# One-core attention and feed-forward block: reordering of the token stage and of the passage from attention to feed-forward

## The diff under test

Token stage: the third group of latents comes ahead of the first key transposes, with VectorE's `low_x(2)` ahead of `scale_keys(0)`; the third turned latents come ahead of the first projection. The second unit is projected ahead of the first scores instead of in step 0, its rotation on GpSimd stands in the preamble, and its queries are transposed in step 1 instead of 3. The third unit is projected in step 3 instead of 2, and the last key group is turned in step 2 instead of 1.

Passage to the feed-forward part: in the last steps VectorE no longer converts weights; all four conversions stand behind the loop. The first output's high half is taken one step sooner, its low half two steps sooner. The last unit's sums are taken, and inverted, after the loop over the outputs. The first three outputs of the second chunk are split (high on ScalarE, low on VectorE instead of GpSimd) ahead of the first layer norm's variances. The shift of the two first norms is made as negated mean on VectorE and times the root on GpSimd, instead of in one operation on VectorE behind other work.

```diff
--- before.py
+++ after.py
@@ -117,10 +117,8 @@
         found = [(what, j) for what, j in side[k]
                  if (p < PAIRS - 1 or what != "absorb" and (what not in ("project", "turn_query") or j < UNITS))
                  and (p > 0 or j >= 0)]
-        if p == 0 and k == 0:
-            found = [("project", 1)]
-        elif p == 0 and k == 3:
-            found = [("turn_query", 1)]
+        if p == 0 and k < 4:
+            found = [[], [("turn_query", 1)], [], [("project", 2)]][k]
         return found
 
     def finishes(p, k):
@@ -531,6 +529,7 @@
             for g in range(4):
                 rope_keys(g, chained)
                 latent_roots(g)
+            rope_group(1, small_tile(1), 2, chained)
 
             def split_map(q):
 
@@ -607,12 +606,18 @@
                 pool.tensor_tensor(o_lo[:, q % 4], out_T[:, q, tokens], o_hi[:, q % 4].bitcast(F32), ALU.subtract)\
                     .then_inc(s["o_lo_ok"], 1)
 
-            low_out(1, 0)
-            norm_root(0)
-            for q in range(1, 4):
+            def root_and_shift(n):
+                pool.wait_ge(s["ln_var"], n + 1)
+                chained(power_of(lrstd[:, :], lvar[:, :], 4))
+                pool.tensor_tensor(lshift[:, :], lshift[:, :], lrstd[:, :], ALU.mult).then_inc(s["lshift_ok"], 1)
+                pool.sem_inc(s["ln_rstd"], 1)
+
+            pool.wait_ge(s["o_lo_ok"], PAIRS + 3)
+            root_and_shift(0)
+            for q in range(3, 6):
                 low_out(1, q)
-            norm_root(1)
-            for q in range(4, PAIRS):
+            root_and_shift(1)
+            for q in range(6, PAIRS):
                 low_out(1, q)
 
             def chunk(c, more):
@@ -778,25 +783,26 @@
             latents(1)
             turn_x(2)
             turn_latents(1)
+            latents(2)
             turn_keys(0)
-            latents(2)
             turn_x(3)
+            turn_latents(2)
             pe.wait_ge(s["w_split"], 1)
             project(0)
-            turn_latents(2)
             turn_keys(1)
             latents(3)
             pe.wait_ge(s["roped"], 1)
             turn_query(0)
             turn_latents(3)
             turn_keys(2)
+            pe.wait_ge(s["q_lo_ok"], 1)
+            project(1)
             pe.wait_ge(s["k_lo_ok"], 3)
-            pe.wait_ge(s["q_lo_ok"], 1)
             score(0)
             pe.wait_ge(s["xT_lo_ok"], 4)
             score(1)
 
-            reader = [("q_lo_ok", 1)]
+            reader = [("qn_ok", 2)]
             for p in range(PAIRS):
                 for k in range(STEPS):
                     g = p * STEPS + k
@@ -807,7 +813,7 @@
                         if g > 0:
                             pe.wait_ge(s["exped"], g)
                         score(g + 2)
-                    if g == 1:
+                    if g == 2:
                         turn_keys(3)
                     before = [what for what, j in sides(p, k)] == ["project"]
                     if not before and LAG <= g < PAIRS * STEPS - 1:
@@ -1116,6 +1122,7 @@
             high_keys(2)
             take_latents(3)
             high_values(2)
+            take_queries(1, 2)
             exponentials(0)
 
             def take_side(p, k, what, j):
@@ -1150,7 +1157,7 @@
                         exponentials(p * STEPS + k + 1)
                     if p * STEPS + k == 0:
                         high_values(3)
-                    if p * STEPS + k == 1:
+                    if p * STEPS + k == 2:
                         high_keys(3)
                     for what, j in finishes(p, k):
                         if what == "weigh":
@@ -1158,9 +1165,9 @@
                     for what, j in sides(p, k):
                         if what not in LATER:
                             take_side(p, k, what, j)
-                    if p == PAIRS - 1 and STEPS - 6 <= k < STEPS - 4:
+                    if p == PAIRS - 1 and STEPS - 7 <= k < STEPS - 5:
                         act.wait_ge(s["projected"], PAIRS * UNITS)
-                        high_out(k - (STEPS - 6), out_T[:, k - (STEPS - 6), 0:512], 1)
+                        high_out(k - (STEPS - 7), out_T[:, k - (STEPS - 7), 0:512], 1)
 
 
             def take_attended(c):
@@ -1203,10 +1210,12 @@
                     high_out(q, out_T[:, q, 0:512], max(q - 2, 1))
                 if q >= 4:
                     high_gate_up(q - 4)
-                if q == 6:
-                    take_sums(LAST, 1)
+            take_sums(LAST, 1)
             for n in range(4, 6):
                 high_gate_up(n)
+            high_out(0, out_T[:, 0, 512:1024], PAIRS - 2)
+            high_out(1, out_T[:, 1, 512:1024], PAIRS - 1)
+            high_out(2, out_T[:, 2, 512:1024], PAIRS)
             take_attended(0)
             take_turned(PAIRS - 1, LAST, UNITS - 2, 0)
             take_turned(PAIRS - 1, LAST, UNITS - 1, 2 * P)
@@ -1223,11 +1232,10 @@
                     m = act.activation(z[:, t, :], src[:, t, :], ACT.Identity, bias=lshift[:, t:t + 1], scale=lrstd[:, t:t + 1])
                 m.then_inc(s[done], 1)
 
-            high_outs(1, range(2))
+            high_outs(1, range(3, 4))
             for n in range(6, 8):
                 high_down(n)
             normalise(0, scores[:, 1].rearrange("p (t d) -> p t d", d=D), "z1_ok")
-            high_outs(1, range(2, 4))
             high_down(8)
             high_outs(1, range(4, 6))
             normalise(1, y1, "z_ready")
@@ -1352,8 +1360,8 @@
             token_variances(3, link)
             latent_squares(0, link)
             token_shifts(3)
+            low_x(2)
             scale_keys(0)
-            low_x(2)
             latent_squares(1, link)
             low_keys(0)
             low_values(0)
@@ -1430,9 +1438,9 @@
                                           -ZERO_POINT, None, ALU.add)
                 m.then_inc(s["wflt_ok"], 1)
 
-            def low_out(q):
-                dve.wait_ge(s["o_hi_ok"], q + 1)
-                dve.tensor_tensor(o_lo[:, q % 4], out_T[:, q, 0:512], o_hi[:, q % 4].bitcast(F32), ALU.subtract)\
+            def low_out(q, c=0):
+                dve.wait_ge(s["o_hi_ok"], c * PAIRS + q + 1)
+                dve.tensor_tensor(o_lo[:, q % 4], out_T[:, q, c * 512:c * 512 + 512], o_hi[:, q % 4].bitcast(F32), ALU.subtract)\
                     .then_inc(s["o_lo_ok"], 1)
 
             for p in range(PAIRS):
@@ -1461,12 +1469,11 @@
                             low_queries(j % 4, p * UNITS + j + 1)
                         elif what == "absorb":
                             take_absorbed(p + 2)
-                    if p == PAIRS - 1 and STEPS - 5 <= k < STEPS - 2:
-                        to_float(k - (STEPS - 5))
-                    if p == PAIRS - 1 and k >= STEPS - 2:
-                        low_out(k - (STEPS - 2))
+                    if p == PAIRS - 1 and k in (STEPS - 4, STEPS - 2):
+                        low_out((k - (STEPS - 4)) // 2)
             dve.wait_ge(s["gmapped"], PAIRS + 1)
-            to_float(3)
+            for n in range(4):
+                to_float(n)
 
 
             def low_up_gate(n):
@@ -1493,7 +1500,7 @@
                     return y1[:, (c % 2) * 4 + t0:(c % 2) * 4 + t0 + n, :]
                 return y1[:, bass.ds((c % 2) * 4 + t0, n), :]
 
-            def variances(src, n, st, mv, var, done, link):
+            def variances(src, n, st, mv, var, done, link, negated=None):
 
                 for t in range(n):
                     m = dve.bn_stats(st[:, t, :], src[:, t, :])
@@ -1502,6 +1509,8 @@
                 for t in range(n):
                     m = dve.bn_aggr(mv[:, t, :], st[:, t, :])
                 link(m)
+                if negated is not None:
+                    dve.tensor_scalar(negated, mv[:, :, 0], -1.0, None, ALU.mult)
                 dve.tensor_scalar(var, mv[:, :, 1], EPS_LN, None, ALU.add).then_inc(s[done], 1)
 
             def normalise(dst, src, n, mv, rstd_):
@@ -1513,22 +1522,17 @@
 
             attended = scores[:, 1].rearrange("p (t d) -> p t d", d=D)
 
-            def first_variances(c, link):
+            def first_variances(c, link, negated=None):
                 dve.wait_ge(s["att_back"], c + 1)
-                variances(attended, 4, lstats[:, :, :], lmv[:, :, :], lvar[:, :], "ln_var", link)
+                variances(attended, 4, lstats[:, :, :], lmv[:, :, :], lvar[:, :], "ln_var", link, negated)
 
             def first_norm(c):
                 dve.wait_ge(s["ln_rstd"], c * 2 + 1)
                 normalise(z[:, :, :], attended, 4, lmv, lrstd).then_inc(s["z1_ok"], 1)
 
-            def first_shift(n):
-                dve.wait_ge(s["ln_rstd"], n + 1)
-                dve.scalar_tensor_tensor(lshift[:, :], lmv[:, :, 0], -1.0, lrstd[:, :], ALU.mult, ALU.mult)\
-                    .then_inc(s["lshift_ok"], 1)
-
-            def second_variances(c, link):
+            def second_variances(c, link, negated=None):
                 dve.wait_ge(s["y1_ok"], c + 1)
```

(12 more changed lines are left out.)

## The program it belongs to

```python
# S = 2048 tokens, DIM = 256; H = 16 heads, NOPE 128, ROPE 64, VDIM 128, KV_RANK 64, HID 704
def attention(x, wq, wkv_a, wkv_b, wo, kv_norm_w):
    q = (x @ wq.T).reshape(B, S, N_HEADS, QK_HEAD)
    q_nope, q_pe = q[..., :NOPE], apply_rope(q[..., NOPE:], cos, sin)
    kv = x @ wkv_a.T
    kv_lat, k_pe = kv[..., :KV_RANK], apply_rope(kv[..., KV_RANK:], cos, sin)
    q_lat = einsum('bshd,hdc->bshc', q_nope, wkv_b_h[:, :NOPE])
    kv_cache = rmsnorm(kv_lat, kv_norm_w)
    scores = (einsum('bshc,btc->bsht', q_lat, kv_cache) + einsum('bshr,btr->bsht', q_pe, k_pe)) * SCALE
    attn = softmax(where(causal, scores, NEG_INF))
    out_lat = einsum('bsht,btc->bshc', attn, kv_cache)
    out = einsum('bshc,hdc->bshd', out_lat, wkv_b_h[:, NOPE:])
    return out.reshape(B, S, N_HEADS * VDIM) @ wo.T

def ffn(x, ...):   # weights are integers: W = (wq - 128) * scale[:, None]
    return qlinear(silu(qlinear(x, gate)) * qlinear(x, up), down)

x = x + layernorm(attention(layernorm(x)))
x = x + layernorm(ffn(layernorm(x)))
```

## The kernel as it stood

| what | value |
|---|---|
| time, median of 3 runs | 1037.07 us (1037.06 to 1038.52) |
| the profiled execution's own time | 1038.6 us |
| its span, first to last instruction | 1036.8 us |
| mean granted TensorE clock | 0.984 |
| TensorE matmul busy | 976.6 us (94%) |
| VectorE busy | 872.3 us (84%) |
| ScalarE busy | 806.7 us (78%) |
| GpSimd busy | 581.6 us (56%) |
| chain that ended last | PE 65%; DVE 23%; POOL 4%; issue 3%; ACT 2%; DMA 2% |

### Its profile

One profiled execution on the slowest core, in us unless ns is written; L12 is line 12 of the kernel. 1 busy time (PEld: TensorE's weight loads), 2 busy tenths in 40 slices (PEclk: granted clock), 3 DMA queues, 4 the chain that ended last, 5 costly groups with the idle time before them and its releaser, 6 DMA issues.

```text
span 1036.8 us, 28070 instructions
## 1 busy us (share of the span) xinstructions
PE 976.6 (94%) x10846; PEld 841.4 (81%) x10846; DVE 872.3 (84%) x1647; ACT 806.7 (78%) x1254; POOL 581.6 (56%) x968
## 2 busy tenths in 40 slices
PE   4789999999999999999999999999999977999997
PEld 3688888898889888988988898889888965787775
DVE  4689989998999899989998898999899985556674
ACT  5589889998899899989988899999999964433321
POOL 4445645565566556655665566566555764456522
PEclk9889999999999999999999999999999989999998
DMA  4099989999999999889999999999899992000100
GB/s 126 1 179 201 173 171 191 203 184 184 189 196 190 187 193 199 182 184 206 197 167 184 191 203 171 201 201 179 180 170 211 195 185 72 1 23 19 40 21 20
DMA packets 594193, 159.98 MB, mean 154 GB/s; under 512 B 580880, under 2 KB 593808, under 8 KB 594064
## 3 DMA queue, kind: packets, MB, share of 16 engines
q1 hardware_dynamic: 594064, 158.23, 80.6%
HBM read 13.47 MB, written 2.10 MB: 15 GB/s over the span
## 4 chain that ended last, share of the span: by engine, by line
PE 65%; DVE 23%; POOL 4%; issue 3%; ACT 2%; DMA 2%; SPq 0%; POOLq 0%; DVEq 0%
PE scores L738 10%; PE scores L740 8%; PE scores L739 8%; DVE prob L1402 7%; DVE scores L1394 6%; PE latent L764 5%; PE latent L766 4%; PE latent L765 4%; PE shared L645 4%; PE scores L645 3%; PE shared L646 3%; PE shared L647 3%; PE scores L647 3%; PE scores L646 3%; DVE negmax L1397 2%
## 5 line engine op out<-in xcount | busy, mean ns | idle before, releaser
L1402 DVE TENSOR_TENSOR prob<-prob 128x640 f16<-128x640 f32 (+7 forms) x384 | 375.2, 977 | 0.0
L1070 ACT ACTIVATE prob<-scores,negmax 128x640 f32<-128x640 f32 (+7 forms) x384 | 330.4, 860 | 30.7 <-DVE negmax L1397 15.4
L1007 ACT ACTIVATE prob<-prob 128x640 f16<-128x640 f32 (+7 forms) x384 | 309.9, 807 | 27.1 <-DMA probT<-prob 2.1
L738 PE MATMUL scores<-kT_hi,q_hi 128*128 128x512 f32 (+2 forms) x688 | 273.6, 398 | 2.8 <-DVE kT_lo L1323 1.4
L1394 DVE CUSTOM_DVE_ANT_0 scores<-scores,mask 128x640 f32<-128x640 f32 (+7 forms) x256 | 219.9, 859 | 50.9 <-PE scores L740 50.9
L764 PE MATMUL latent<-v_hi,probT 128*128 128x65 f16 x2176 | 243.8, 197 | 5.2 <-DMA probT<-prob 5.0
L764 PEld LDWEIGHTS latent<-v_hi,probT 128*128 128x128 f16 x2176 | 197.1, 97 | 55.1 <-issue 31.9
L740 PE MATMUL scores<-kT_hi,q_lo 128*128 128x512 f32 (+2 forms) x688 | 241.4, 351 | 0.0
L739 PE MATMUL scores<-kT_lo,q_hi 128*128 128x512 f32 (+2 forms) x688 | 240.6, 350 | 0.0
L765 PE MATMUL latent<-v_lo,probT 128*128 128x64 f16 x2176 | 240.3, 192 | 0.0
L766 PE MATMUL latent<-v_hi,probT 128*128 128x65 f16 x2176 | 239.0, 193 | 0.0
(11 more groups left out here) (202 smaller groups left out, 1803.5 us busy)
## 6 DMA issues: line engine op xcount, KB each, us to landing
probT<-prob SPq DMA_TRANSPOSE x384, 3.8
out_T<-L_attn_x SPq DMA_DIRECT2D x4, 512.0 KB, 5.7
wqn<-L_attn_wq SPq DMA_DIRECT2D x8, 256.0 KB, 4.1
wo_sb<-L_attn_wo SPq DMA_DIRECT2D x16, 128.0 KB, 2.8
x_res<-L_attn_x SPq DMA_DIRECT2D x4, 512.0 KB, 4.0
out<-result SPq DMA_DIRECT2D x8, 256.0 KB, 2.1
wqr<-L_attn_wq SPq DMA_DIRECT2D x16, 64.0 KB, 3.1
w_int<-L_ffn_wq_down SPq DMA_DIRECT2D x2, 352.0 KB, 5.3
```

Of the source, the lines that this page charges most:

```text
L738: pe.matmul(dst, qh, kh, start=True, stop=False)
L1007: return act.activation(dst, src, ACT.Copy, **kw)
L1070: act.activation(prob[:, g % PROB_SLOTS, 0:w], scores[:, g % SCORE_SLOTS, st["first"]:st["first"] + w], ACT.Exp, bias=negmax[:, r, part:pa ...
L1402: dve.tensor_tensor(split_of(g, 1), prob[:, g % PROB_SLOTS, 0:w], split_of(g, 0), ALU.subtract)\
```

## Measured

The kernel now needs 0.66% less time.

| what | before | after |
|---|---|---|
| time, median of 9 runs each | 1037.57 us | 1029.84 us |
| range of the runs | 1033.13 to 1041.8 us | 1028.77 to 1034.58 us |
| the profiled execution's own time | 1038.6 us | 1029.09 us |
| its span | 1036.8 us | 1026.9 us |
| mean granted TensorE clock | 0.984 | 0.990 |

The ratio is 0.9934, with a 95% interval of 0.9917 to 0.9951: 6.8 us faster, between 5.1 and 8.6 us. Times and ratios are those of fast runs: one run of the kernel with VectorE's order and the late sums together took 1312.01 us, at a mean granted clock of 0.659, and is left out. The two profiled executions lie 9.9 us apart, more than the medians, so a single trace of this kernel is read with some 2 us of doubt.

A forecast was written before the change was run, and what follows sets the result against it. TensorE was taken to bound most of the kernel (976.6 us busy of 1036.8). Gains of 3 + 1.5 + 0.5 + 1.5 = 6.5 us, less 0.5 us for new waits, took 1037.07 us to 1031.0 us, range 1026.5 to 1036.5 us.

The forecast's parts named there:

- of 4.2 us of TensorE waits in the token stage, 3 us reach the end: Token stage: second projection fills the first gap, rotation starts earlier; of three TensorE waits, 4.2 us, 3 us reach the end.
- its way to a slower kernel: Second unit's transposes wait some 3 us for rotation, late sums' scaling holds attended transposes 3 us: 1040 us; slower 0.08.
- all new waits: Whole kernel: 0.5 us taken off the summed gain of 6.5 us for waits the change newly causes.
- conversions behind the loop and an earlier first output, 1.5 us: End of attention: VectorE's conversions of 0.60 and 0.76 us leave the chain, first output split two steps sooner: 1.5 us.
- last sums later, 0.5 us, because the last outputs' transposes may hold TensorE: End of attention: last sums at 860.25 us go behind the weight splits they held back; 0.5 us, as transposes may hold TensorE.
- shifts on GpSimd, 1.5 us: Tail: VectorE's two shifts, 1.13 and 1.24 us on the chain, become GpSimd products of 0.4 us each: 1.5 us.

## Looking back

### Why the sum held while its terms did not

**Main cause.** Most of the gain lies in the 40 us behind attention's last scores, in two waits of TensorE that were ended by operations standing at the wrong place in VectorE's and ScalarE's programs. With only VectorE's order of the last steps changed and the last sums taken later, the kernel took 1032.12 us against 1037.68 us, ratio 0.9953 (0.9936 to 0.9970), while the whole change has 0.9934 (0.9917 to 0.9951). The stretch from the last scores to the first attended chunk's transposes is 36.1, 36.1 and 35.7 us in the three traces that have both parts, 37.8 with VectorE's order alone, 39.2 with the late sums alone, and 41.4 to 41.9 in the three that have neither. TensorE's listed waits in it are 8.2 us before and 3.1 us after the change, which is 5.1 of the 5.5 us. The granted clock differs too, 6.8 us at half clock in that stretch before and 3.4 us after, but it does not set the length: in the kernel that has everything but the token stage's part the stretch has no half clock at all and is still 36.1 us long, because what the faster clock gave came back as waits: 2.1 us for the transposing DMA, where the whole change has 1.4 us, and 1.0 us for VectorE's low half ahead of the first attended product, where it has 0.2 us.

**The forecast time.** 1031.0 us was forecast and 1029.84 us measured, inside the range of 1026.5 to 1036.5 us, and the direction was the forecast one. That the total came so near is luck in part, for no term had its size. By the ratios of the four parts run alone the token stage gave 0.6 us (3 forecast), VectorE's order 2.6 (1.5), the late sums 2.4 (0.5), the two layer norms 0.7 (1.5). The four ratios multiply to 0.9939, close to the 0.9934 of the whole.

**Step: of 4.2 us of TensorE waits in the token stage, 3 us reach the end.** This failed in size. Two of the three waits went, for the third key group's low half and for the second unit's low queries, 1.4 us each. The third, 1.4 us for GpSimd's rotation, grew: the second unit's query transposes, moved two steps forward, waited 3.9 us, as the rotation stood behind GpSimd's last latent root. With this part alone TensorE's listed waits from 35 to 66 us were 8.3 us, with the change 8.4 us, and 6.9 us before. The token stage alone measured 1036.80 against 1037.62 us, ratio 0.9994 (0.9979 to 1.0009); with the token stage alone put back as it was, the rest of the change took 1031.06 us against 1037.68 us, ratio 0.9954 where the whole has 0.9934, some 2 us more. The traces cannot fix the number either: with the token stage unchanged, six traces start the 17th exponential anywhere between 79.5 and 82.2 us (mean 81.4), the earliest of them in the one with the shortest half-clock time of the six, 10.2 us; the two with it changed start it at 78.5 and 79.7 us (mean 79.1), with 6.8 us of half clock each. A gain of 0.6 to 2.3 us fits all of it. How much of that is order and how much a clock that this order keeps up was not separated. The forecast named the new wait, at some 3 us, as its way to a slower kernel, and took 0.5 us for all new waits in its sum. The wait was real; that an earlier start made up for it is how the traces look (the first exponential comes at 43.7 us, before 46.1 us), within the doubt of the clock.

**Step: conversions behind the loop and an earlier first output, 1.5 us.** Direction and mechanism held, the size was too small. The step counted the two conversions on VectorE's chain; the larger effect was on the other side of the same engine's order: TensorE stood idle 3.7 us until VectorE's first low half at 843.75 us, and waits 0.2 us now. The row for this wait has no releaser, only "issue"; VectorE's low half ended 0.09 us before TensorE started, and with this part alone the wait was 0.5 us and the profile named that half as its end. How much of it was the conversions' and how much the half's own late place was not run apart: the three conversions ahead of it took 0.67, 0.83 and 0.48 us, so at most some 2 of the 3.7 us. Alone, this part shortened the stretch by 3.8 us (41.6 to 37.8) and measured 1034.36 us against 1037.62 us, ratio 0.9975 (0.9958 to 0.9992), 2.6 us. The forecast left out what the moved conversions hold back: they free the buffers for the next weights, and VectorE, which waited for no weights before, waits 3.1 us for the up weights and 1.4 us for the down weights after the change.

**Step: last sums later, 0.5 us, because the last outputs' transposes may hold TensorE.** Too small again. The hold did not come: GpSimd's last scaling ends at 854.80 us, and the output transposes, due at 855.32 us behind the attended products, start without a wait. The wait that went was 1.5 us for the sixth weight transposes by the profile, and 1.9 us between TensorE's starts (861.67 to 863.56). Alone, the part measured 1034.94 us against 1037.62 us, ratio 0.9977 (0.9963 to 0.9991), 2.4 us, and shortened the stretch by 2.4 us.

**Step: shifts on GpSimd, 1.5 us.** The operations became shorter as forecast, 0.21 us each for 1.13 and 1.24, less even than the 0.4 us taken; GpSimd's products of 128x4 in the kernel before already took 0.20 us. The step that failed is that this saving reaches the end whole. Alone, the part measured 1037.16 against 1037.62 us, ratio 0.9993 (0.9976 to 1.0010), 0.7 us. In its trace the second norm ends 13.8 us after the first attended chunk's transposes instead of 15.7 us, and TensorE's product of the seventh output, which hangs on it through ScalarE's and GpSimd's halves in both kernels, starts 1.8 us sooner. Of that 0.5 us is left at the second chunk's transposes, 22.7 us for 23.3. From that product to those transposes it takes 7.0 us with 3.4 us at half clock, and 5.6 us in the kernel before, which has none there; two kernels without this part (the token stage alone, the late sums alone), but with 3.4 us at half clock between the two chunks' transposes, took 23.5 and 23.6 us from one to the other. So at equal clock the part is worth 0.8 to 0.9 us in single traces. In the whole change even that is not seen: this stretch is 23.5 us long, and 23.1 us with the token stage put back. In these two VectorE waits 1.4 and 2.3 us for the down weights, and the first norm's statistics start 1.8 and 2.9 us after the transposes instead of 1.2 us. With VectorE's order and the late sums but without this part the stretch took 25.6 us. TensorE's listed waits in it were then 4.5 us, less than the 5.5 us before, but 10.2 us of it ran at half clock; whether splitting the three outputs ahead prevents that is not shown, and the timed ratios show no difference (0.9953 without this part, 0.9954 with it).

**The granted clock.** It was not in the sum. In the kernel before it fell at 842.2 us, in the middle of TensorE's idle time of 3.72 us. Behind that idle time, which ends with the first attended product, the rows have matmuls of 128x512 start 0.43 us apart, the lower level of 1.2 GHz; from 849 us on they start 0.23 us apart, 2.4 GHz. The Trainium skill, page "TensorE: Matmul & The Clock Gate", section "Wait — 56ns, not 53.3ns?", states 426.7 and 215.7 ns for N = 512 at the two levels; the trace agrees with the first and is slightly longer at the second. The kernel before has these 6.8 us at half clock from 842.2 us, the kernel after 3.4 us from 835.6 us, but another 3.4 us from 873.1 us. Across eight traces (before, after, and six kernels with parts of the change) the time from the second chunk's transposes to the end jumps between 144.9 and 146.7 us with code that is the same there: the three short ones lack a stretch of 3.4 us at half clock some 30 us before the end. That is the size of the doubt in one trace.

### What to carry to other kernels

Where an engine runs its program in order, look behind the last wide stage for the first operation that the next stage needs, and for everything that stands in front of it without being needed: here conversions of weights together with a late-placed low half, and a copy of sums, held back TensorE by 3.7 and 1.9 us. An operation that is moved later holds back what waits for it: here the next loads of weights, for which VectorE then waited. An "issue" wait has a cause too; set the end of every possible producer beside the start of the consumer. Before crediting a shorter chain with all that it saves, look for the other inputs of its first operation and for what the clock does behind it: here a norm chain 1.8 us shorter gave 0.5 us in its own trace. And where single traces differ by the clock, set the half-clock time beside each stretch and compare stretches that have the same.

### What the runs showed of the hardware

A VectorE operation on 128x4 elements took 1.13 and 1.24 us, as long as GpSimd's subtraction beside it. Timeline of the kernel before, GpSimd's row and VectorE's, twice:

```profile
871.24 1.26 POOL L607 TENSOR_TENSOR o_lo<-out_T,o_hi 128x512 fp32r<-128x512 f32 x1
...
879.19 2.53 POOL L607 TENSOR_TENSOR o_lo<-out_T,o_hi 128x512 fp32r<-128x512 f32 x2
```

```profile
871.40 1.12 DVE L1526 SCALAR_TENSOR_TENSOR lshift<-lmv,lrstd 128x4 f32<-128x4 f32 x1
...
879.26 1.23 DVE L1526 SCALAR_TENSOR_TENSOR lshift<-lmv,lrstd 128x4 f32<-128x4 f32 x1 [0.47 <-POOL lrstd L574]
```

VectorE's shift starts 0.16 us after GpSimd's subtraction and ends 0.02 us after it (872.52 and 872.50 us). In the token stage an operation of the same shape and form (`shift`) took 0.16 and 0.15 us, at 8.52 and 19.86 us, with no GpSimd operation running. The Trainium skill, page "SBUF — State Buffer", section "Who interferes with whom", says that a VectorE instruction with two SBUF inputs contends with a GpSimd instruction that reads SBUF, that the shared ports are an exclusive lock, and that issue order decides who blocks; the two ends agree with it. No run here moved GpSimd's subtraction alone, so this is read from the traces and not isolated.
